# X in five transfers, row search first, and key norms in three parts, in layer 0 of a graph and mixing network

**Profile.** One profiled execution on the slowest core, in us unless ns is written; L12 is line 12 of the kernel. 1 busy time (PEld: TensorE's weight loads), 2 busy tenths in 40 slices (PEclk: granted clock), 3 DMA queues, 4 the chain that ended last, 5 costly groups with the idle time before them and its releaser, 6 DMA issues. The chain is left out here.

```text
span 3115.9 us, 39356 instructions
## 1 busy us (share of the span) xinstructions
PE 2521.9 (81%) x11427; PEld 1580.9 (51%) x11427; DVE 1872.0 (60%) x4583; ACT 1072.2 (34%) x2685; POOL 1601.8 (51%) x1707
## 2 busy tenths in 40 slices
PE   2759777764498778999999999999986885937993
PEld 1424322223376435565666666565655774625562
DVE  4565677765695104888887878788877886010001
ACT  1336433331231231525343343425331565412220
POOL 0645577776200006777777777777725543033333
PEclk9969888886699888999999999999996997978996
DMA  3534466663100226757666666766632000115653
GB/s 131 149 127 153 146 200 201 206 207 118 50 6 1 83 105 170 228 179 230 210 203 222 211 205 206 228 186 221 211 123 80 1 1 16 54 42 174 194 186 118
DMA packets 211222, 450.54 MB, mean 145 GB/s; under 512 B 47481, under 2 KB 128289, under 8 KB 206433
## 3 DMA queue, kind: packets, MB, share of 16 engines
q0 software_dynamic: 94720, 276.02, 29.3%
q1 hardware_dynamic: 112148, 168.13, 15.4%
q10 hardware_dynamic: 4160, 4.10, 0.4%
HBM read 304.71 MB, written 143.32 MB: 144 GB/s over the span
## 5 line engine op out<-in xcount | busy, mean ns | idle before, releaser
L2393 PE MATMUL ZU<-M,XNT 128*125 128x512 f32 (+1 forms) x1600 | 709.1, 566 | 1.3 <-ACT M L2489 1.3
L491 POOL DMA_INDIRECT G<-normalised_rows,SRC x416 | 407.4, 979 | 199.4 <-issue 115.2
L2393 PEld LDWEIGHTS ZU<-M,XNT 128*125 128x125 f32 x1600 | 295.2, 187 | 215.8 <-issue 193.6
L2515 ACT ACTIVATE PHI<-ZU,nb 125x256 f32<-125x256 f32 x400 | 188.2, 474 | 438.2 <-DVE nb L2581 423.4
L2122 POOL DMA_INDIRECT kv<-keys_and_values,SRC x272 | 270.5, 995 | 85.4 <-issue 82.0
L516 DVE SCALAR_TENSOR_TENSOR G<-G,SAME 128x256 f32<-128x256 f32 x416 | 202.1, 486 | 138.8 <-DMA G<-normalised_rows,SRC 108.6
L2115 POOL DMA_INDIRECT X<-queries,DST x208 | 203.2, 977 | 128.7 <-issue 58.8
L2115 POOL DMA_INDIRECT q<-queries,DST x208 | 207.1, 996 | 71.4 <-issue 59.4
L2436 PE MATMUL UP<-KO,PQT 128*125 128x257 f32 x800 | 209.0, 383 | 9.4 <-DVE ACC L2594 8.0
L2404 PE MATMUL AP<-PHI,XN 125*128 125x256 f32 x800 | 205.8, 379 | 0.0
L2404 PEld LDWEIGHTS AP<-PHI,XN 125*128 125x128 f32 x800 | 151.8, 190 | 69.3 <-issue 11.0
(11 more groups left out here) (446 smaller groups left out, 5112.8 us busy)
## 6 DMA issues: line engine op xcount, KB each, us to landing
running_sums<-G SPq DMA_DIRECT2D x104, 512.0 KB
running_sums<-kv SPq DMA_DIRECT2D x34, 1088.0 KB, 6.2
running_sums<-X SPq DMA_DIRECT2D x18, 1088.0 KB, 6.5
G<-normalised_rows,SRC POOLq DMA_INDIRECT x416
keys_and_values<-OUT SPq DMA_DIRECT2D x25, 253.9 KB
kv<-keys_and_values,SRC POOLq DMA_INDIRECT x272, 4.6
rows_by_expert<-zeros SPq DMA_DIRECT2D x8, 500.0 KB
XR<-rows_by_expert SPq DMA_DIRECT2D x8, 500.0 KB
```

Source lines behind the costliest of these rows:

```text
L491: self.nc.gpsimd.indirect_dma_start(out=self.G[:, t, :], out_offset=None, in_=self.table, in_offset=bass.IndirectOffsetOnAxis(ap=self.k.SR ...
L2393: ins = nc.tensor.matmul(ZU[0:P, g % 3, lo:512], XNT[:, c, n * P:n * P + P], M[g // T % 3][:, c, lo:512], start=(c == 0), stop=(c == KC - ...
L2515: nc.scalar.activation(PHI[b][:], ZU[0:P, g % 3, KD:512], ACT.Exp, bias=nb[:, b:b + 1]).then_inc(phi_ready, 1)
```

**Timings so far.**

| what | us |
|---|---|
| median of three runs | 3112.4 |
| the profiled execution, its own time | 3117.72 |
| its span | 3115.9 |
| VectorE's first operation on X | 31.81 |
| first gather of a `dst` row | 70.10 |
| first gather of edge rows, prologue | 77.80 |
| last instruction of VectorE in the prologue | 171.28 |
| first gather of edge rows, mix stage | 173.86 |
| last gather of edge rows | 723.72 |
| last instruction of VectorE in the mix stage | 732.82 |
| busy over the span: PE, DVE, ACT, POOL | 81%, 60%, 34%, 51% |

**Reference program.**

```python
xn = _layernorm(x, axis=-1)
# gnn: sums of the normalised rows of an edge's source, by its destination (dst is sorted)
out = segment_sum(take(xn @ weight, src), dst, num_segments=3125) + bias
# mix: 8 heads of 32; q and k are normalised, pairs of their elements are products with v
qn = _normalize(q * scale) * (scale * temperature); kn = _normalize(k) * scale
kv_mod = einsum('bhni,bhnj,bhne->bhije', kn, kn, vN);  kv = einsum('bhnd,bhne->bhde', kn, vN)
y = A * einsum('bhni,bhnj,bhije->bhne', qn, qn, kv_mod) + ... ;  y = y[..., 1:] / y[..., :1]
x = x + out + (y @ Wproj.T + bproj)
```

**Modification.** X is loaded in five transfers with a semaphore each, and the first moments of an item wait for its own transfer. `prepare` of `LastEdges` runs before the moments; the rows of `dst` are gathered into two halves of a buffer twice as large, each with its own semaphore, so that two batches can be under way, and the counts are written in place. The edge gathers of the prologue begin after the second batch. The weights are loaded into a part of QKV's own space. In the mix stage the norms of a batch of keys are three functions, with sums of edges between them, and the numbers of sums are others: 38 quarters beside the keys where there were 28.

```diff
@@ LastEdges
+        self.drow = s.sb("drow", [P, 2 * B, TE], I32)
+        self.found, self.counted = s.sem("rows_found"), s.sem("rows_counted")
+        self.gathered = [s.gather_sem("gathered0"), s.gather_sem("gathered1")]
...
     def item(self, v, i):
-        v.wait_ge(self.gathered, (i + 1) * 16 * B)
-        for b in range(B):
...
-        v.tensor_copy(self.cnt[:, bass.ds(i * B, B)], self.c5[:])
-        v.tensor_copy(k.HAS[:, bass.ds(i * B, B)], self.h5[:])
-        v.tensor_copy(self.stage_row[:], self.rowi[:, bass.ds(i * B + B, B)]).then_inc(self.staged, 1)
-        v.drain()
+        v.wait_ge(self.gathered[i % 2], (i // 2 + 1) * 16 * B)
+        for n in range(i * B, i * B + B):
+            row, node = self.drow[:, n % (2 * B), :], k.NODE[:, n:n + 1]
+            v.tensor_scalar(scratch[:], row, node, 0.0, ALU.is_le, ALU.add, accum_out=self.cnt[:, n:n + 1])
             v.drain()
+            v.tensor_scalar(scratch[:], row, node, 0.0, ALU.is_equal, ALU.max, accum_out=k.HAS[:, n:n + 1])
+            last = v.drain()
+        last.then_inc(self.counted, 1)
...
     def pool(self, pool, i):
-        pool.wait_ge(self.staged, i + 1)
+        if i == 0:
+            pool.wait_ge(self.found, 1)
+        if i >= 2:
+            pool.wait_ge(self.counted, i - 1)
@@ stage_edges
-                sp.dma_start(k.X, node_rows(a["x"])).then_inc(x_loaded, 16)
+                for i in range(ITERS):
+                    sp.dma_start(k.X[:, i * B:(i + 1) * B, :], node_rows(a["x"])[:, i * B:(i + 1) * B, :]).then_inc(x_loaded[i], 16)
                 sp.wait_ge(loaded, 112)
-                sp.wait_ge(x_loaded, 16)
@@ stage_prologue
-        wq = s.sb("wq", [128, 6, D])
-        wp = s.sb("wp", [128, 2, D])
+        wq = k.QKVB[:, 21 * 3 * D:23 * 3 * D].rearrange("p (r d) -> p r d", d=D)
+        wp = k.QKVB[:, 23 * 3 * D:23 * 3 * D + 2 * D].rearrange("p (r d) -> p r d", d=D)
@@ gpsimd
                 last_edges.pool(pool, 0)
+                last_edges.pool(pool, 1)
                 pool.wait_ge(stored[0], 16 * 3)
                 pool.wait_ge(stored[1], 16 * 2)
-                for i in range(1, ITERS):
-                    for e in range(2 * i - 2, 2 * i):
+                for i in range(2, ITERS):
+                    for e in range(2 * i - 4, 2 * i - 2):
                         edges.pool(pool, e)
                     last_edges.pool(pool, i)
+                for e in range(2 * ITERS - 4, AHEAD):
+                    edges.pool(pool, e)
@@ vector
                 def moments(i):
+                    v.wait_ge(x_loaded[i], 16)
...
+                last_edges.prepare(v)
                 moments(0)
...
-                last_edges.prepare(v)
                 edges.begin(v)
...
                 last_edges.item(v, 0)
-                for i in range(1, ITERS):
-                    for e in range(2 * i - 2, 2 * i):
+                last_edges.item(v, 1)
+                for i in range(2, ITERS):
+                    for e in range(2 * i - 4, 2 * i - 2):
                         edges.sub(v, e // 4, e % 4)
                     last_edges.item(v, i)
                 last_edges.finish(v)
+                for e in range(2 * ITERS - 4, AHEAD):
+                    edges.sub(v, e // 4, e % 4)
@@ stage_layer0_mix, vector
+                keys_squared(0)
                 keys_normalised(0)
-                keys_normalised(1)
-                for i, count in enumerate((7, 6, 6)):
-                    sums(count)
-                    keys_normalised(i + 2)
-                sums(4)
+                keys_finished(0)
+                sums(2)
+                for i, later in enumerate((5, 5, 5, 3)):
+                    keys_squared(i + 1)
+                    sums(1)
+                    keys_normalised(i + 1)
+                    sums(1)
+                    keys_finished(i + 1)
+                    sums(later)
                 queries_squared(0)
+                sums(1)
                 queries_normalised(0)
-                sums(5)
+                sums(9)
```

More of the change, by code:

```diff
@@ L181, in __init__ @@
         self.pc = s.sb("pc", [P, T])
-        self.rowi = s.sb("rowi", [P, T + B], I32)
-        self.drow = s.sb("drow", [P, B, TE], I32)
-        self.stage_row = s.sb("stage_row", [P, B], I32)
+        self.rowi = s.sb("rowi", [P, T], I32)
+        self.drow = s.sb("drow", [P, 2 * B, TE], I32)
         self.cnt = s.sb("cnt", [P, T])
-        self.c5 = s.sb("c5", [P, B])
-        self.h5 = s.sb("h5", [P, B])
-        self.staged, self.gathered = s.sem("rows_staged"), s.gather_sem("gathered")
+        self.found, self.counted = s.sem("rows_found"), s.sem("rows_counted")
+        self.gathered = [s.gather_sem("gathered0"), s.gather_sem("gathered1")]
     def prepare(self, v):
@@ L198, in prepare @@
         v.drain()
-        v.tensor_copy(self.rowi[:, 0:T], pc[:])
-        v.memset(self.rowi[:, T:T + B], 0)
-        v.drain()
-        v.tensor_copy(self.stage_row[:], self.rowi[:, 0:B]).then_inc(self.staged, 1)
+        v.tensor_copy(self.rowi[:], pc[:]).then_inc(self.found, 1)
     def item(self, v, i):
-        k, scratch, drow = self.k, self.scratch, self.drow
-        v.wait_ge(self.gathered, (i + 1) * 16 * B)
-        for b in range(B):
-            node = k.NODE[:, bass.ds(i * B + b, 1)]
-            v.tensor_scalar(scratch[:], drow[:, b, :], node, 0.0, ALU.is_le, ALU.add, accum_out=self.c5[:, b:b + 1])
-            v.drain()
-            v.tensor_scalar(scratch[:], drow[:, b, :], node, 0.0, ALU.is_equal, ALU.max, accum_out=self.h5[:, b:b + 1])
-            v.drain()
-        v.tensor_copy(self.cnt[:, bass.ds(i * B, B)], self.c5[:])
-        v.tensor_copy(k.HAS[:, bass.ds(i * B, B)], self.h5[:])
-        v.tensor_copy(self.stage_row[:], self.rowi[:, bass.ds(i * B + B, B)]).then_inc(self.staged, 1)
-        v.drain()
+        k, scratch = self.k, self.scratch
+        v.wait_ge(self.gathered[i % 2], (i // 2 + 1) * 16 * B)
+        for n in range(i * B, i * B + B):
+            row, node = self.drow[:, n % (2 * B), :], k.NODE[:, n:n + 1]
+            v.tensor_scalar(scratch[:], row, node, 0.0, ALU.is_le, ALU.add, accum_out=self.cnt[:, n:n + 1])
+            v.drain()
+            v.tensor_scalar(scratch[:], row, node, 0.0, ALU.is_equal, ALU.max, accum_out=k.HAS[:, n:n + 1])
+            last = v.drain()
+        last.then_inc(self.counted, 1)
     def finish(self, v):
@@ L228, in pool, with stage_edges @@
     def pool(self, pool, i):
-        pool.wait_ge(self.staged, i + 1)
+        if i == 0:
+            pool.wait_ge(self.found, 1)
+        if i >= 2:
+            pool.wait_ge(self.counted, i - 1)
         table = self.k.a["dst"].rearrange("(p t) -> p t", p=EP)
[L231 to L237, removed]
+        for n in range(i * B, i * B + B):
+            self.k.nc.gpsimd.indirect_dma_start(out=self.drow[:, n % (2 * B), :], out_offset=None, in_=table,
+                                                in_offset=bass.IndirectOffsetOnAxis(ap=self.rowi[:, n:n + 1], axis=0)
+                                                ).then_inc(self.gathered[i % 2], 16)
+def stage_edges(k, last_edges, x_loaded):
     nc, a = k.nc, k.a
@@ L252, in stage_edges @@
         rows_ps = s.ps("rows_ps", [EP, 2, 512])
-        x_loaded = s.sem("x_loaded")
         loaded, none, wide_ready, rows_ready = s.sem("loaded"), s.sem("none"), s.sem("wide_ready"), s.sem("rows_ready")
@@ L303, in _ @@
                 v.wait_ge(rows_ready, 1)
-                v.tensor_copy(firstrow[:], rows_ps[0:P, 0, 0:EP])
+                v.tensor_copy(last_edges.firstrow[:], rows_ps[0:P, 0, 0:EP])
                 v.tensor_copy(lastrow[:], rows_ps[:, 1, 0:EP])
@@ L317, with stage_prologue @@
 AHEAD = 8
-def stage_prologue(k, s0, last_edges, edges):
+def stage_prologue(k, s0, last_edges, edges, x_loaded):
     nc, a = k.nc, k.a
@@ L347, in _ @@
             def _(sp):
-                sp.dma_start(wq[:], chunks(a["L0_mix_Wqkv"])).then_inc(weights_loaded, 16)
-                sp.dma_start(wp[:], chunks(a["L0_mix_Wproj"])).then_inc(weights_loaded, 16)
+                sp.dma_start(wq, chunks(a["L0_mix_Wqkv"])).then_inc(weights_loaded, 16)
+                sp.dma_start(wp, chunks(a["L0_mix_Wproj"])).then_inc(weights_loaded, 16)
                 for i in range(ITERS):
@@ L630, in normalised, with keys_squared, keys_normalised, keys_finished @@
                         v.tensor_tensor(out[:, b:b + H, :], RAW[:, b:b + H, :], bcast(nr[:, b:b + H], DH), ALU.mult)
-                def keys_normalised(i):
-                    u = UW[i % 2]
-                    own, own_squares = u[:, :, 1:1 + DH], u[:, :, 1 + DH:UWW]
+                def keys_squared(i):
                     if i >= 2:
                         v.wait_ge(phi_used, 2 * B * (i - 1))
-                    squared(1, i * B, B, own_squares)
-                    normalised(1, B, own, i)
+                    squared(1, i * B, B, UW[i % 2][:, :, 1 + DH:UWW])
+                def keys_normalised(i):
```

(11 more changed lines are left out.)

**Predicted.** Layer 0 was taken as bounded by GpSimd's gathers: 38 (earlier first gather) + 50 (less idle) - 20 (longer tail) = 68 us, nearly all on the path. That gave 3044 us, with 3022 to 3074 holding it 8 times in 10.

**Outcome.** The edit saved 1.0% of the run time.

The changed kernel takes 3082.24 us (median of four runs, 3077.25 to 3086.78), where the kernel before takes 3114.39 (3111.0 to 3118.27, four runs). The ratio is 0.9896, with a 95% interval of 0.9876 to 0.9916: about 32 us faster, or 1.0%. The forecast was 3044 us, range 3022 to 3074.

What follows compares the result with a forecast made beforehand.

Steps and rivals of the forecast that it cites:

- The stores finish at about 62 us: Prologue: stores of normalised rows end at about 62 us; the mix stage's first gather moves from 173.9 to about 136: 38 us.
- 15 to 20 of 70 us idle will be left, worth 50: Mix stage: splitting the key norms keeps the buffer fuller, leaving 15 to 20 of 70 us idle, a gain of 50 us.
- A tail of 30 us, costing 20: End of mix stage: ten more quarters summed beside the keys make a tail of about 30 us where there were 9.
- The later stages may lose to PE's clock: After layer 0: denser work lowers PE's clock; later stages, 81% PE, lose 3% of 2,380 us, for 3116 us in all.

**Why the prediction was wrong.**

The direction and the mechanism were right, the size was not: 68 us were forecast, 32.2 were measured. The forecast was that the gain comes from an earlier and denser stream of gathers on GpSimd, less a longer tail.

The main cause of the gain is the prologue's order of gathers: the rows of `dst` are searched and gathered before the normalised rows are there, two batches ahead. With the changed prologue alone the kernel took 3088.83 us against 3115.39, 26.6 us of the whole; with the changed mix stage alone it took 3110.23, 5.2 us. Before, GpSimd gathered the first row of `dst` at 70.1 us and the mix stage's first edges at 173.9, 103.8 us for 25 row gathers, 32 edge gathers and the waits between. In the changed kernel ten row gathers fall into the time in which GpSimd waits for the normalised rows anyway, and 69.9 to 144.4, 74.5 us, hold the rest. The 29.3 us between these are 15 us for the ten row gathers (1.5 us each), about 8.5 for four waits of 1.85 to 3.20 us for the counting of the batch before, and 4.8 at the barrier (15.65 us of idle became 10.87); about 1 us is left over. Shortest and longest of the four waits, and the barrier, in the kernel before:

```profile
89.39 1.37 POOL L232 DMA_INDIRECT drow<-dst,stage_row  x1 [1.85 <-DVE stage_row L216]
...
130.46 1.36 POOL L232 DMA_INDIRECT drow<-dst,stage_row  x1 [3.20 <-DVE stage_row L216]
...
173.86 0.97 POOL L491 DMA_INDIRECT G<-normalised_rows,SRC  x1 [15.65 <-POOLq L108]
```

Two of its parts were tried by themselves. With one batch in flight and the search still early, the mix stage's first gather came at 161.0 us and the kernel took 3093.65 us: the second batch is worth 16.6 us at that gather, and what is left of the changed prologue, the early search above all, 12.9. With X in one transfer instead of five it came at 147.4 us and the kernel took 3083.97 us in one run, within the scatter of the changed kernel: the five transfers bring nothing that can be told.

**"The stores finish at about 62 us": wrong, 8 us.** The edge gathers started at 69.9 us, and the mix stage's first at 144.4 where 136 was forecast; the term gave 29.5 us and not 38. What followed was forecast rightly: 74 us from the first edge gather to the mix stage's first, and 74.5 measured. The stores were not earlier at all, but later: by the packet records the last of the 5,120-byte packets that carry them ends at 66.5 us before and at 69.3 after. The 77.8 us of before was set by the row gathers (the first at 70.1 us, five of 1.5) and not by them. And SyncE's queue, which carries X, the weights and the stores, had little idle time to give: in the kernel before it had moved 4.95 MB by 45 us and 7.14 MB by 62 us, 121 to 123 GB/s from 4 us on. PE's projection waits for the same queue and began at 66.2 us where 58 was forecast. In the changed kernel ten row gathers of 208 KB each (125 rows of 416 integers) were put beside it. From 23 to 45 us the changed kernel's DMA view shows:

```profile
q0 software_dynamic: 1577, 2.05, 33.5%
q1 hardware_dynamic: 794, 1.88, 26.4%
```

(packets, MB, share of the 16 engines' time.) SyncE's queue, q1, moved 1.88 MB in these 22 us, where it moved 2.58 MB in the kernel before. It was a little ahead until then (2.63 MB for 2.37 from 4 to 23 us), so by 45 us it was behind by 0.45 MB, 4.50 for 4.95; at 121 GB/s that is 3.7 us. With only five row gathers there, in the kernel with one batch in flight, it was not behind (4.99 MB), and the last normalised rows came at 55.98 us, as before the change, where they came at 59.52 with ten. So ten row gathers delay the stores by some 3 to 4 us, and five do not; no run took them all away. The weights' place in the queue is not it: with this 1 MB on another engine's queue the edge gathers started at 69.5 us. Nor is VectorE's start: 14.6 us later with X in one transfer, it moved them by 2.3 us.

Even the kernel whose last normalised rows came 3.5 us sooner started its edge gathers at 69.7 us, and all six kernels with the early search between 69.5 and 72.8. The last store is slow in all of them, as it was before: in the changed kernel it is issued at about 61.2 us and the gathers that wait for it start at 69.9, some 8.7 us, where VectorE's waits for the stores before it show about 4.8 each; with one batch it is about 58 to 69.7. From 61.5 to 69.9 us the queue moved 1.49 MB, and the store is 0.64 MB; the rest belongs to nine loads of about 1.5 MB in all that SyncE issues right behind it. In all six kernels the first edge gather starts 0.2 us after the last of these loads is issued (69.71 and 69.91 us in the changed kernel, 69.53 and 69.74 with one batch). So the loads do move beside the last store. That they hold it up fits these numbers and is not shown: no run issued them later.

**"15 to 20 of 70 us idle will be left, worth 50": wrong, about 30 us; the largest error.** The gaps gave 19.2 us. Two things were off. The 70 was the stage's gather span, 551 us, less 384 gathers at 1.25; but they take 1.28 to 1.29 each, in every kernel, as 976 ns and an issue of 0.30 us already said, so 59.4 us of it were gaps and some 11 were pace. And 40.2 us of gaps were left; four more kernels with the same mix stage left 29.8 to 34.6, still well over the 15 to 20 forecast. Place by place in the changed kernel: the gap at the first two key norms (12.24 us) is gone, and so are those at the fourth and fifth (4.92 and 5.76); the one at the third norm went only from 15.99 to 14.8, the one at the first query norm from 6.08 to 5.27, and the two at the step between keys and queries were 20.1 us where they were 14.5; in the other four kernels with this mix stage they were 11.1 to 14.9, so this growth is one of the profile and not of the change. The third norm still waits twice, now with one quarter of sums between: 8.96 us for PE to be through with the first batch, and 7.70 us for ScalarE, which takes this square root only after a row of squares of the keys for PE (before: 1.78 and 9.90). The gather queue can be four quarters ahead at most, and stops. The changed kernel's timeline:

```profile
212.78 0.94 POOL L492 DMA_INDIRECT G<-normalised_rows,SRC  x1 [5.76 <-DVEq L518]
...
225.48 0.94 POOL L492 DMA_INDIRECT G<-normalised_rows,SRC  x1 [8.01 <-DVEq L518]
...
388.22 0.94 POOL L492 DMA_INDIRECT G<-normalised_rows,SRC  x1 [13.81 <-DVEq L518]
...
399.22 1.21 POOL L492 DMA_INDIRECT G<-normalised_rows,SRC  x1 [6.31 <-DVEq L518]
```

The first two rows are the third norm. The last two are the step between keys and queries, in which VectorE makes no sums for about 20 us (364.9 to 385.3); the change does not touch its code. I had read the waits as a total and put them all down to the key norms, without looking at where each stands.

**"A tail of 30 us, costing 20": right in kind, 7 us too dear.** The tail is 21.6 us where it was 8.2, so it costs 13.4. But what it pays for is worth no more than it costs. With the norms in three parts and 28 quarters beside the keys as before, the tail was 8.3 us and the gaps 44.4, 15 to 16 us less than in the two kernels with the norms in one piece (59.4 and 60.4). So cutting the norms in three brings the gain of the mix stage by itself. The ten quarters more take another 4 to 15 us from the gaps and put 13 to 14 on the tail: from its first gather to its end the stage takes 545.5 us without them and 547.8 to 554.7 with them, in one profile of a kernel without and of five with them. They let PE wait 30.8 us at the end of the keys where it waits 2.1 without them.

**"The later stages may lose to PE's clock": did not happen.** After the mix stage the program took 2382.8 us before and 2381.7 after, and between 2380.6 and 2386.7 in all eight kernels.

The sum as measured: 29.5 (first gather) + 19.2 (gaps) - 13.4 (tail) - 1.3 (the gathers' own time) = 34.0 us at the end of the stage, where 38 + 50 - 20 = 68 was forecast.

**What to carry to other kernels.**

When one engine's queue of equal operations bounds a stage, write its end as first start, plus count times measured pace, plus gaps, plus tail, and list the gaps one by one with their place before saying which of them a change removes: here a total of 59 us was spread over the norms of five batches of keys, one of queries, and a step that the change left alone. Before you forecast that a transfer will land earlier because it is issued earlier, see whether its queue had any idle time to give: here it had little, and the work put beside it made the stores later. Work that the bottleneck queue can do while it must wait anyway is gained in full (15 us for ten gathers), and a second batch in flight takes the consumer's time out of its stream. Moving the consumer's work from one phase to another brought nothing here, since the total of the queue is fixed: what it took from the gaps it put on the tail, and another engine waited 31 us where the work was now too dense.

**What was unexpected of the hardware.**

PE's granted clock in the step between keys and queries differs between kernels, and the gaps of the gather queue differ with it. In the changed kernel PE stood idle from 338 to 369 us, and the clock was at its lower level of 1.2 GHz (0.50 of full speed) for most of that time and on to beyond 390 us, though PE worked again from 369. PE's busy time, clock, DMA share and GB/s of that kernel in three stretches:

```profile
340.00:360.00 20.00, 0.00 (x0) 0.51 0.65 220
370.00:390.00 20.00, 16.38 (x58) 0.50 0.18 60
390.00:410.00 20.00, 14.15 (x64) 0.84 0.47 160
```

With 28 quarters beside the keys, where PE had worked without a pause up to that step:

```profile
300.00:320.00 20.00, 20.00 (x256) 1.00 0.34 108
330.00:350.00 20.00, 16.38 (x87) 0.86 0.25 76
```

VectorE then waited 4.72 us for a matmul result at 392 us in the changed kernel, and 1.98 us for the same result with X in one transfer. The 20 us from PE's restart in this step hold 16.3 to 16.4 us of busy PE in all eight kernels. Their granted clock, and the two gaps of the gather queue there:

| kernel | PE idle before, us | granted clock | gaps, us |
|---|---|---|---|
| after | 30.8 | 0.50 | 20.1 |
| changed prologue alone | 8.9 | 0.51 | 16.4 |
| before | 9.0 | 0.71 | 14.5 |
| after, weights on ScalarE's queue | 30.7 | 0.78 | 14.9 |
| after, X in one transfer | 29.9 | 0.84 | 13.6 |
| after, one batch of row gathers in flight | 30.4 | 0.84 | 13.9 |
| after, 28 quarters beside the keys | 2.1 | 0.84 | 14.8 |
| changed mix stage alone | 29.5 | 0.91 | 11.1 |

The two kernels that stayed at the lower level have the largest gaps, and how long PE had been idle does not say which these are. So a slow clock on an engine that is not the bottleneck seems to add some 2 to 6 us of gaps to the one that is. No run set the clock, so this is read from one profile each and not shown; and by as much the single profiles scatter.
